# Modulation layer in two matmuls with the row finished around an addition on VectorE, and a gate layer that waits for the norm bank by bank

### What is the reference?

```python
x = x + _L0_cond_ref(x, itok_B_0_7, L0_cond_weight, L0_cond_bias)
# and, with the block's own names, x + this:
ctx = causal_ema(x, tau_ctx)
gate_in = jnp.concatenate([x, ctx], axis=-1)
wg = jax.nn.sigmoid(jnp.einsum('btc,ec->bte', gate_in, Wg) + bg)
gated = x * wg
h1 = jax.nn.gelu(jnp.einsum('btc,hc->bth', x, Wn1) + bn1, approximate=False)
mod = 0.5 + jax.nn.sigmoid(jnp.einsum('bth,dh->btd', h1, Wn2) + bn2)
traces = jax.vmap(lambda tau, m: causal_ema(gated * m[..., None], tau))(tau_raws, jnp.moveaxis(mod, -1, 0))
temporal = jnp.einsum('dbtc,dc->btc', traces, jax.nn.softmax(blend, axis=0))
gate = jax.nn.sigmoid(jnp.einsum('btc,ec->bte', temporal, Wtemp) + btemp)
soma = jax.nn.gelu(jnp.einsum('btc,ec->bte', x, Wsoma) + bsoma, approximate=False)
out = jnp.einsum('btc,ec->bte', soma * gate, Wout)
# layer norm of out over its last axis, times gamma, plus beta
```

### Which lines change?

The weights of the modulation layer, 128 columns wide but with only two in use, now hold the low half in columns 32 and 33 beside the high half in columns 0 and 1. One matmul with the high half of `h1` gives both products in different rows of the bank, and a second one adds high times low. ScalarE copies rows 32 and 33 down to partitions 0 and 1, VectorE adds them to rows 0 and 1 (before the norm's third statistics, or ahead of the norm in step 0), and ScalarE then applies Tanh and the addition of 2, behind its first Gelu of the soma layer. The gate layer waits for the norm's subtraction of one bank before it writes that bank.

```diff
+LOW_AT = QP
+        mod_low = h1[0:D]
@@ TensorE
                         if k == 0 and o == 2:
-                            need(pe, mod_th, n)
+                            need(pe, mod_sum, n)
@@ modulation
                 need(pe, h1_lo, n + 1)
-                split_mm(bank, [wn2[:, h] for h in (HI, LO)], [h1s[:, h] for h in (HI, LO)],
-                         True, True).then_inc(mod_mm, 1)
+                pe.matmul(bank, wn2[:, 0], h1s[:, HI], start=True, stop=False)
+                pe.matmul(bank, wn2[:, 1], h1s[:, LO], start=False, stop=True).then_inc(mod_mm, 1)
@@ gate_layer
-                need(pe, ln_centred, n * KT)
-                for o in range(KT):
+                for o in range(KT):
+                    need(pe, ln_centred, (n - 1) * KT + o + 1)
                     gate_of_y(o)
                     gate_of_ctx(n, o)
@@ ScalarE, hidden
                 need(act, mod_mm, n)
+                need(act, mod_sum, n)
@@ ScalarE, modulation
-                need(act, mod_done, n * 16)
+                need(act, mod_sum, n)
                 need(act, mod_mm, n + 1)
-                act.activation(mod_row[:], bank[0:D], ACT.Tanh, bias=half_bn2[:], scale=0.5).then_inc(mod_th, 1)
+                act.activation(mod_low, bank[LOW_AT:LOW_AT + D], ACT.Copy).then_inc(mod_up, 1)
+
+            def mod_factor(n):
+                need(act, mod_sum, n + 1)
+                act.activation(mod_row[:], mod_row[:], ACT.Tanh, bias=half_bn2[:], scale=0.5).then_inc(mod_th, 1)
+                need(act, mod_th, n + 1)
+                act.activation(mod_row[:], mod_row[:], ACT.Copy, bias=2.0).then_inc(mod_two, 1)
@@ ScalarE, soma_act
                        .then_inc(soma_done, 1)
+                    if o == 0:
+                        mod_factor(n)
@@ ScalarE, step
                 modulation(n + 1)
                 if before_last:
+                    mod_factor(n + 1)
                     residual_with_beta(n + 1)
@@ ScalarE, start
             modulation(0, psA[:, 2])
             split_weight(AT_G + 6)
+            split_weight(AT_G + 7)
             first_soma_act(2)
-            split_weight(AT_G + 7)
+            mod_factor(0)
             first_soma_act(3)
@@ VectorE, decays_and_blend
-                dve.tensor_copy(wn2[:, HI], w2wide[:]).then_inc(n2_hi, 1)
+                dve.tensor_copy(wn2[:, 1], w2wide[:])
+                dve.tensor_copy(wn2[:, 0], w2wide[:]).then_inc(n2_hi, 1)
                 dve.wait_ge(n2_hi, 1)
-                minus(wn2[:, LO], w2wide[:], wn2[:, HI]).then_inc(n2_done, 1)
+                minus(wn2[:, 0, LOW_AT:LOW_AT + D], w2wide[:, 0:D], wn2[:, 0, 0:D]).then_inc(n2_done, 1)
@@ VectorE, modulation
-            def modulation(n):
-                need(dve, mod_th, n + 1)
-                dve.tensor_scalar(mod_row[:], mod_row[:], 2.0, None, ALU.add).then_inc(mod_two, 1)
+            def modulation(n, bank=psB[:, 2]):
+                need(dve, mod_done, n * 16)
+                need(dve, mod_up, n + 1)
+                dve.tensor_tensor(mod_row[:], bank[0:D], mod_low, ALU.add).then_inc(mod_sum, 1)
@@ VectorE, norm
-                    if before_last and j == 2:
+                    if j == 2 and not first:
                         modulation(n + 1)
@@ VectorE, first_step
-                norm(0)
                 modulation(1)
+                norm(0, first=True)
@@ VectorE, step
-                norm(n, before_last=before_last)
-                if not before_last:
-                    modulation(n + 1)
+                norm(n)
```

More of the change, by code:

```diff
@@ L154, in build @@
         mod_th, mod_two = sem("mod_th"), sem("mod_two")
+        mod_up, mod_sum = sem("mod_up"), sem("mod_sum")
         mod_sent, mod_done = sem("mod_sent"), sem("mod_done")
@@ L411, in first_gate_layer @@
                 gate_of_ctx(0, 1)
-                pe.wait_ge(mod_th, 1)
+                pe.wait_ge(mod_sum, 1)
                 gate_of_y(2)
@@ L438, in last_gate_layer @@
                     if o == 3:
-                        pe.wait_ge(mod_th, n + 1)
+                        pe.wait_ge(mod_sum, n + 1)
                     bank = psB[:, LAST_BANK[o]]
@@ L1067, in last_soma_gate, with norm @@
                 low(3)
-            def norm(n, last=False, before_last=False):
+            def norm(n, last=False, first=False):
                 def stats_of(j):
@@ L1192, in _ @@
             split_weight(AT_G + 5)
-            modulation(0)
+            modulation(0, psA[:, 2])
             for i in range(6, 8):
```

### What does the profiler show before the change?

One profiled execution on the slowest core, in us unless ns is written; L12 is line 12 of the kernel. 1 busy time (PEld: TensorE's weight loads), 2 busy tenths in 40 slices (PEclk: granted clock), 3 DMA queues, 4 the chain that ended last, 5 costly groups with the idle time before them and its releaser, 6 DMA issues.

```text
span 564.3 us, 7000 instructions
## 1 busy us (share of the span) xinstructions
PE 555.3 (98%) x2452; PEld 459.7 (81%) x2452; DVE 488.0 (86%) x744; ACT 211.6 (38%) x350; POOL 76.1 (13%) x100
## 2 busy tenths in 40 slices
PE   7999999999999999999999999999999999999995
PEld 7888888788888888888888888888888888888884
DVE  4799989898996988889897997969979699799966
ACT  4971543224523245242453216331172322631240
POOL 0000014100240004300042000520005100061002
PEclk9999999999999999999999999999999999999999
DMA  7744120422013200142102330031300311005101
GB/s 238 249 132 112 37 75 0 129 46 89 0 48 103 75 37 0 75 149 67 45 1 76 74 112 1 0 112 37 112 0 0 113 38 38 0 1 149 38 0 74
DMA packets 29950, 37.86 MB, mean 67 GB/s; under 512 B 3030, under 2 KB 19414, under 8 KB 29030
## 3 DMA queue, kind: packets, MB, share of 16 engines
q1 hardware_dynamic: 29490, 37.53, 22.2%
q10 hardware_dynamic: 436, 0.02, 0.0%
HBM read 20.73 MB, written 8.42 MB: 52 GB/s over the span
## 4 chain that ended last, share of the span: by engine, by line
PE 82%; DVE 11%; ACT 3%; issue 2%; DMA 1%; SPq 0%; POOLq 0%; DVEq 0%; POOL 0%; ACTq 0%
PE psA L312 12%; PE psA L313 12%; PE psA L314 12%; PE psB L313 10%; PE psB L314 10%; PE psB L312 10%; PE psA L484 4%; PE psA L487 4%; PE psA L483 4%; DVE tr L965 2%; DVE cts L888 1%; DVE tr L1022 1%; DVE wg L888 1%; DVE tr L885 1%; DMA res<-in_w_subj 1%
## 5 line engine op out<-in xcount | busy, mean ns | idle before, releaser
L852 POOL TENSOR_TENSOR res<-res,beta_b 128x512 f32<-128x512 f32 x28 | 51.3, 1865 | 392.7 <-DVE xs_sgs L888 392.7
L1022 DVE TENSOR_TENSOR_SCAN tr<-decay,tr_last,tr 128x512 f32<-128x512 f32 x64 | 78.5, 1269 | 0.0
L888 DVE TENSOR_TENSOR cts<-tr,cts 128x512 fp32r<-128x512 f32 x64 | 50.7, 794 | 5.8 <-ACT cts L669 5.8
L669 ACT ACTIVATE cts<-tr 128x512 fp32r<-128x512 f32 x32 | 20.3, 634 | 88.9 <-DVE tr L1029 88.7
L965 DVE TENSOR_TENSOR_SCAN tr<-decay,ctx_last,y 128x512 f32<-128x512 f32 x32 | 53.5, 1710 | 0.0
L692 ACT ACTIVATE th<-psA,half_b 128x512 f32<-128x512 f32 x24 | 16.6, 690 | 86.6 <-PE psA L314 86.6
L885 DVE SCALAR_TENSOR_TENSOR tr<-th,blend,mod 128x512 f32<-128x512 f32 x64 | 45.3, 749 | 1.1
L314 PE MATMUL psB<-xs_sgs,wl 128*128 128x512 f32 x116 | 45.1, 389 | 0.0
L312 PE MATMUL psB<-xs_sgs,wl 128*128 128x512 f32 x116 | 45.1, 389 | 0.0
L313 PE MATMUL psB<-xs_sgs,wl 128*128 128x512 f32 x116 | 45.1, 389 | 0.0
L312 PE MATMUL psA<-ys,wg 128*128 128x512 f32 x112 | 43.7, 390 | 0.3 <-DVE normed L885 0.3
(11 more groups left out here) (183 smaller groups left out, 1245.2 us busy)
## 6 DMA issues: line engine op xcount, KB each, us to landing
res<-normed SPq DMA_DIRECT2D x64, 128.0 KB, 2.7
out<-res SPq DMA_DIRECT2D x32, 256.0 KB, 2.0
xraw<-in_x_t SPq DMA_DIRECT2D x7, 1024.0 KB, 5.0
mod<-mod_rows SPq DMA_DIRECT2D x8, 512.0 KB, 3.7
xraw<-in_x_t SPq DMA_DIRECT2D x4, 256.0 KB, 5.2
res<-in_w_subj SPq DMA_DIRECT2D x4, 256.0 KB, 5.3
res<-in_w_g SPq DMA_DIRECT2D x4, 256.0 KB, 3.6
res<-in_w_temp SPq DMA_DIRECT2D x4, 256.0 KB, 2.9
```

What stands on the lines that cost most here:

```text
L669: act.activation(cts[:, tr_slot(c), HI], tr0[:, c % 2], ACT.Copy).then_inc(bl_hi, 1)
L852: pool.tensor_tensor(res[:, j], res[:, j], beta_b[:], ALU.add).then_inc(res_beta, 1)
L888: return dve.tensor_tensor(dst, a, bits(hi), ALU.subtract)
L1022: dve.tensor_tensor_scan(buf, decay[:, 1 + d:2 + d].to_broadcast([P, N]), buf, tr_last[:, d, c:c + 1], ALU.mult, ALU.add).then_inc(trace, 1)
```

### What were the times without the change?

| | us |
|---|---|
| median of 3 runs | 565.83 (565.74 to 566.28) |
| the profiled execution's own time | 566.43 |
| its span in the trace | 564.3 |
| TensorE busy (PE) | 555.3, 98% of the span, 2452 matmuls |
| VectorE busy (DVE) | 488.0, 86% |
| ScalarE busy (ACT) | 211.6, 38% |
| mean granted TensorE clock | 0.998 of full speed |

### What happened to the run time?

New time over old: 0.9965, so close to no change.

Over 7 executions of each, the changed kernel took 564.17 us (563.51 to 564.63) and the kernel before 566.28 us (565.74 to 567.06). The ratio is 0.9965 with a 95% interval of 0.9956 to 0.9975, so the change is worth 0.35%, or 2.0 us (1.4 to 2.5). The profiled execution took 564.03 us itself, its span is 561.8 us.

The account below looks back on a forecast made before the run. The prediction took TensorE to bound the kernel nearly everywhere and summed 565.83 - 1.81 - 0.65 = 563.4 us. It gave 562.8 to 564.7 us 8 times in 10, and faster by over 0.2% a chance of 0.89.

Parts of the forecast that it names:

- first term: In TensorE's steps: one matmul fewer per tile, eight in all, each counting in full, 8 x 0.2267 = 1.81 us.
- second term: At the turn from step 0 to step 1: waiting for bank 0 alone closes a TensorE hole of 0.65 us.
- bank 0 was free some 4 us before the fourth subtraction ended: At the turn from step 0 to step 1: bank 0's subtraction was over some 4 us earlier.
- the turns behind step 0: Later steps: fourth subtraction ends at 305.9, gate layer starts near 309, so bank-wise waits gain nothing.
- new addition on VectorE: Ahead of the third statistics: 0.6 us replaces 0.41, operands ready; subtractions move about 0.6 us against 3 us of slack.
- strongest way to a slower kernel: Step 0: row finished 2 to 4 us later, VectorE's wait reaches TensorE, similar stalls in steps, 567.5 us; slower 0.04.

### Why was the prediction right, and where a size was off?

The main cause of the gain is the eight matmuls taken away, one from the modulation layer of each tile. TensorE has no free time, so each gives back its full 0.2267 us. Steps went from 68.68 to 68.46 us, and with a third matmul put back into every modulation layer of the changed kernel, and nothing else, they were 68.68 us apart again and the kernel took 565.65 us instead of 564.17. The prediction's first term, 8 x 0.2267 = 1.81 us, held: the distance is 1.5 us by those medians, 1.9 us by the ratios to the kernel before in each set (0.9998 and 0.9965), and 1.8 us by the spans less the later start. Against the kernel with the row finished later, measured in the same set (564.33 us), it is 1.3 us. The times alone spread by that much; the distance between steps, the same in every step, carries the point.

The second term was 0.65 us for a gate layer that waits for the norm's subtractions bank by bank and no longer for all four. Its mechanism held, but its size was off. The prediction took a hole of 0.65 us in TensorE's work at the turn from step 0 to step 1 from the starts of two weight loads. Between the matmuls themselves the hole was 0.54 us. More important, it was read from one execution and taken as a constant. The kernel before with the bank-wise wait alone took 565.59 us against 565.81, a gain of 0.22 us; the interval of the ratio (0.9987 to 1.0005) holds both zero and 0.65 us. In its trace the norm's fourth subtraction was over at 101.70 us, just before the gate layer began at 101.77, where the full wait would have cost next to nothing. 1.81 + 0.22 = 2.0 us stands beside the 2.0 us measured (1.4 to 2.5) and the 2.46 us forecast. That the first two agree so well is in part luck: in the other set of executions the kernel with both parts of the change and the row finished later gained 1.5 us. 563.4 us was forecast and 564.17 us measured, within the range. Part of that distance is the level itself: the kernel before had a median of 565.83 us in the three runs of the forecast and 566.28 us in the seven beside the result.

The prediction subtracted the two parts as if each stood alone. It said that the hole closes also with the new addition ahead of that norm, but not that the two parts need each other. In the changed kernel VectorE adds for 0.68 us ahead of the norm of step 0, and TensorE reaches the gate layer two matmuls sooner, those of the first and the second tile: its last soma matmul of step 0 starts at 101.43 us in place of 102.00, of which 0.11 is an earlier start and 0.46 the two matmuls. With the wait for all four subtractions put back into it, TensorE stood still for 1.43 us at that turn and the kernel took 565.47 us, with a ratio of 0.9995 (0.9986 to 1.0004) to the kernel before. Without the bank-wise wait most of the gain of the matmuls would have been lost in step 0. The bank-wise wait is worth little in the old order and 1.1 to 1.7 us in the new one, by whether it is read from the same set, the medians (1.3 us) or the ratios.

The prediction also said that bank 0 was free some 4 us before the fourth subtraction ended. In the trace it was free at 97.32 us, 5.3 us before 102.61; nothing hangs on the difference.

The prediction said that the turns behind step 0 gain nothing from the bank-wise wait, because the norm is done before the gate layer starts. That held: at the end of step 3 the fourth subtraction ends at 304.88 us and the gate layer starts at 307.03, a slack of 2.15 us where about 2.4 was forecast.

The new addition on VectorE, of the two products in the row, was put at 0.6 us and took 0.67, in place of one of 0.41. It found its operands ready, as forecast. The Trainium skill, "VectorE: DVE Perf Modes", gives in the table of its section on the TRN2 errata 120 cycles, and one more for each element where no faster mode divides them, at 0.96 GHz for a read from PSUM. By that an estimate is 632 / 0.96 = 0.66 us, and the trace agrees.

The prediction's strongest way to a slower kernel was that the row of the first tile is finished 2 to 4 us later, so that VectorE waits for the spread row and passes the wait on to TensorE. It did not come about. For the first tile the row was finished at about 35.6 us instead of 33.8, but it was sent at 36.5 against 36.4, and the traces began at 43.61 against 43.52. A wait of that kind did appear one step later: VectorE waited 1.60 us for the spread row, and TensorE lost nothing, with 48.24 us from its gate layer to its output layer against 48.22 us in a step without the wait. Even with the row finished some 8 us later, behind the last Gelu of the soma layer, the kernel took 564.33 us. So neither the slack that VectorE has against TensorE, nor the early end of the row, sets the time.

### What carries over to other kernels?

Where the distance between steps equals the number of matmuls times the distance between two of them, a matmul saved counts in full, and work or waits on the other engines cost nothing as long as TensorE's next input is in time: do this division first. A narrow weight leaves columns of the array free, and two products that share the moving operand fit into one matmul, here at the price of a copy of 0.59 us on ScalarE and an addition of 0.67 us on VectorE in each step. When work is taken from the engine that bounds the kernel, it reaches the next handover sooner: look whether a coarse wait there, harmless before, now takes the gain back, and read such a hole in more than one execution before giving it a size.

### What did the runs show that I had not expected?

- A row that is finished early is not sent early. In step 3 it was ready at 301.09 us and sent at 306.61, behind four stores in the same queue of which the last waits for the norm. In step 1 it was sent 1.3 us later than before (105.77 against 104.48), although it had been ready since 97.27.
- The start differs by more than a microsecond from one execution to the next: TensorE's first matmul on data was at 6.95 to 8.33 us in the traces of these kernels. Little of it reaches the end. The kernel with the earliest start, 1.16 us ahead of the changed one, had holes of 0.50 + 0.11 and 0.31 + 0.08 us up to 19.2 us, where TensorE waited for weights and the first `y`, and its last soma matmul of step 0 was 0.13 us ahead. But it shifts VectorE against TensorE by some tenths, and so changes what a wait between them costs. The changed kernel (first matmul at 8.11 us) and the one with the row finished later (7.05 us) both start their last soma matmul of step 0 at 101.43, but the fourth subtraction starts at 102.58 in the one and at 102.25 in the other. The kernel before (8.22 us) and the same with the bank-wise wait alone (7.26 us) have it at 101.86 and 100.95, 0.91 us apart, with TensorE 0.46 us apart. No run changed the start alone, so that it is the reason is not shown.
- The Trainium skill, "TensorE: Matmul & The Clock Gate", section "Back-to-back issue gap", gives about 216 ns (N / 2.4 + 2.5) for a single matmul of 512 columns and a sustained roofline of about 131 ns. Here the 302 matmuls of a step took 226.7 ns each at a granted clock of 1.00. The measurement decides, and the first figure is the nearer one.
